# Local attention of the last stage: key scaling and token shift on GpSimd, query scaling inside the exponential, and new instruction orders

## The chip, the cores and the metric

The kernel runs on one core of a Trainium2 chip. The metric is the device time of one execution in microseconds (us). Five engines work on a core, each through its own instructions in order and each waiting on semaphores of the others: TensorE (PE in the profile; PEld are its weight loads), VectorE (DVE), ScalarE (ACT), GpSimd (POOL) and SyncE (SP), which issues most DMAs.

## The reference

Two blocks follow one another over 16 sequences of 512 tokens with 128 features: retention and a mixture of experts in the first, a linear attention and a local transformer in the second. The change lies in the attention half of the local transformer alone, which has two layers (`L_DEPTH = 2`), eight heads of 64 and a window of 64 tokens:

```python
def _layer(x, wqkv, qs, ksc, wo, lg, lb, w1, b1, w2, b2):
    h = shift_token(x)                  # upper 64 features come from the token before
    q, k, v = jnp.split(h @ wqkv, 3, axis=-1)
    q = l2norm(q) * qs
    k = l2norm(k) * ksc
    q, k = rotary_xpos(q, k)            # x * cos + rotate_half(x) * sin, scaled
    o = local_attention(q, k, v)        # softmax over own window and the one before
    x = x + o @ wo
    ...                                 # then a gated feed-forward half
```

`l2norm` divides each head's 64 numbers by their norm; the rotation is linear, so that factor may be applied before or after it.

## The kernel before

All parts run one after the other in one program. The part concerned is `l1_local`, and in it the loop of `step_a`, run once for each layer. Features lie on the 128 partitions. A sequence is cut into four chunks of 128 tokens (`C = 4`), so a layer has 64 rounds of `step_a`; the first four and the last few are written out, the others stand in a hardware loop over sequences. In each engine's block `step_a` writes out that engine's instructions of a round by hand; this order is the schedule. A round is a software pipeline: chunk `at` is projected while chunk `at-1` is transposed and scored (`one`), `at-2` goes through softmax (`two`) and `at-3` is normalized and projected back (`three`).

What a chunk goes through, with the lines of the kernel before:

- Token shift (`shift_in`, L992 to L999, DVE): the chunk is copied, upper half moved by one token, into a rounded part `hs_hi` and a remainder `hs_lo`. For chunks 1 to 3 this is done a round ahead; for the first chunk of a sequence it stands at the start of its own round.
- PE makes Q, K and V in three products of three matmuls each (L44 to L46), into the PSUM banks Q, K and MIX.
- ACT squares Q and K (L894, L901), DVE sums the squares by head (`ss`, L1014), POOL clamps them and raises them to -1/2 (`rs`, L1124, L1126; 16 columns: 8 heads of Q, 8 of K).
- DVE multiplies Q and K with the cosine and sine tables (`ra`, L968, and `rb`, L969), adds both (L1025) and scales by `rs` (`qn`, L1002, one instruction for Q, one for K).
- PE transposes `qn` (L745), ACT copies the results out (`qT` L890, `kT` L898). PE makes scores for four heads at a time (L754), in two halves that share two banks.
- DVE adds the mask and takes the row maximum (L980), and negates it (`nmx`, L984). ACT takes the exponential with `nmx` as its bias and sums the rows (L880, eight per chunk, each with a small read of the accumulator).
- PE transposes the probabilities, ACT copies them (`pt`, L886), PE multiplies with the values (L769; ACT has copied V into `vt`, L909, and `vw`, L915 and L916), DVE divides by the row sums (`on`, L1042).
- PE transposes `on`, ACT copies (`oT`, L904), PE projects back (L803), DVE adds to the residual stream `xw` (L1020).

The layer's feed-forward half (`step_b`) begins when the last chunk has been added.

Of the kernel before, what the change touches and what calls it, by code (L numbers as in the profile page):

```python
# [563 lines left out]
def l1_local(nc, ctx, g, w):  # L564
# [70 lines left out]
    hs_done = sem("hs_done")  # L635
    q_mm = sem("q_mm")
# [54 lines left out]

    def heads_of(half, r):

        return [4 * half + r, 4 * half + 2 + r]
# [33 lines left out]
    def _(pe):  # L728

        for x in (q_mm, k_mm, v_mm, tq_mm, tk_mm, slo_mm, shi_mm, pt_mm, pv_mm, ot_mm, wo_mm, t_mm, u_mm, g_mm, a_mm, f2_mm):  # L730
            pe.sem_inc(x, 1)
# [4 lines left out]
        with pe.Fori(0, L_DEPTH) as l:  # L736
# [3 lines left out]
            def step_a(i, c):  # L740
                at = base + (i * C + c)

# [5 lines left out]
                def scores(half):  # L748
                    cc = (c - 1) % C
# [9 lines left out]
                def probs_T(half):  # L759
                    transposes(R0 + 1, lambda b: pb[:, c % 2, b, :], [(k, 4 * half + k) for k in range(4)]).then_inc(pt_mm, 1)  # L760

                def values(half):
                    cc = (c - 2) % C
                    pe.wait_ge(pt_ev, (at - 2) * 2 + (half + 1 + 2 * START))
# [8 lines left out]
                one, two, three, now = (chunk_range(i, c, k) for k in (1, 2, 3, 0))  # L773
                if one:
                    pe.wait_ge(qnq_done, at + START)
                    pe.wait_ge(v_ev, at + START)
                    transposes(MIX, lambda b: qn[:, 0, b * P:(b + 1) * P], [(b, b) for b in range(4)]).then_inc(tq_mm, 1)
                if now:
                    pe.wait_ge(hs_done, at + (1 + START))
                    pe.wait_ge(sq_done, at + START)  # L780
                    pe.wait_ge(ab_done, at + START)
                    split_matmul(pe, bank[:, Q, :], (hs_hi[:, c % 2, :], hs_lo[:, c % 2, :]), (w_qkv_hi[:, 0, :], w_qkv_lo[:, 0, :])).then_inc(q_mm, 1)
                if one:
                    pe.wait_ge(qn_done, at + START)
                    pe.wait_ge(tq_ev, at + START)
                    transposes(MIX, lambda b: qn[:, 1, b * P:(b + 1) * P], [(b, b) for b in range(4)]).then_inc(tk_mm, 1)
                if now:
                    split_matmul(pe, bank[:, K, :], (hs_hi[:, c % 2, :], hs_lo[:, c % 2, :]), (w_qkv_hi[:, 1, :], w_qkv_lo[:, 1, :])).then_inc(k_mm, 1)
                if three:
                    pe.wait_ge(on_done, at + (START - 2))  # L790
                    pe.wait_ge(res_done, at + (START - 3))
                    transposes(R0, lambda b: on[:, b * P:(b + 1) * P], [(b, b) for b in range(4)]).then_inc(ot_mm, 1)
                if two:
                    pe.wait_ge(elo_done, at + (START - 1))
                    pe.wait_ge(pt_ev, (at - 2) * 2 + 2 * START)
                    probs_T(0)
                if now:
                    pe.wait_ge(tk_ev, at + START)
                    split_matmul(pe, bank[:, MIX, :], (hs_hi[:, c % 2, :], hs_lo[:, c % 2, :]), (w_qkv_hi[:, 2, :], w_qkv_lo[:, 2, :])).then_inc(v_mm, 1)
                if three:  # L800
                    pe.wait_ge(ot_ev, at + (START - 2))
# [3 lines left out]
                if one:  # L805
                    pe.wait_ge(tk_ev, at + START)
                    pe.wait_ge(mhi_done, at + (START - 1))
                    scores(0).then_inc(slo_mm, 1)
                if two:
                    pe.wait_ge(on_done, at + (START - 2))  # L810
                    values(0)
                    pe.wait_ge(ehi_done, at + (START - 1))
                    probs_T(1)
                if one:
                    pe.wait_ge(mlo_done, at + START)
                    scores(1).then_inc(shi_mm, 1)
                if two:
                    values(1).then_inc(pv_mm, 1)
# [43 lines left out]
    def _(act):  # L862
        for x in (sq_done, tq_ev, tk_ev, v_ev, elo_done, ehi_done, ot_ev, hn_done):
# [4 lines left out]
        with act.Fori(0, L_DEPTH) as l:  # L868
# [4 lines left out]
            def step_a(i, c):  # L873
                at = base + (i * C + c)
                one, two, three, now = (chunk_range(i, c, k) for k in (1, 2, 3, 0))

                def exps(half, lag, wait, done):
                    act.wait_ge(wait, at + (START + 1 - lag))
# [3 lines left out]
                    a.then_inc(done, 1)  # L882

# [1316 lines left out]
```

## Time and profile before

| what | us |
|---|---|
| median of 3 runs (lowest to highest) | 4351.72 (4350.93 to 4360.17) |
| the profiled execution | 4355.18 |
| its span, first to last instruction | 4353.4 |
| rounds of `step_a` in layer 0, from the first shift to the last addition to `xw` | 727.56 |
| the same in layer 1 | 727.11 |
| one sequence, four rounds, in the middle of layer 0 | 44.37 |

Over the whole span PE is busy for 83%, DVE for 78%, ACT for 69%, POOL for 33%. These are means over stages with different limits, so the rows below are taken from the stage that is changed. The profile follows the chain of waits back only through the last microseconds, in the output stage, and says nothing of this one. In a timeline a row gives the start, the length, the engine, the line and operation, output and inputs, and in brackets how long the engine had sat idle and what released it. Instructions that follow each other on an engine can overlap: the step from one start to the next is then shorter than the length.

### The profile page before, as it was taken

Reading aid. Unit: us, or ns where it says so; the run is one execution under the profiler, and the core shown is the slowest. Engines: PE = TensorE matmul, PEld = TensorE weight load, DVE = VectorE, ACT = ScalarE, POOL = GpSimd, SP = SyncE. Lnnn points to the kernel's source line nnn. Section 1 sums busy time; section 2 is a strip of 40 time slices with the busy share of each in tenths; the row PEclk is TensorE's granted clock in tenths of the full one; section 3 lists DMA queues with packets and bytes.
Section 4 is the critical chain, followed back from the end, with each engine's and each line's share of the span. In section 5 each row is a group of like instructions: output and inputs, shape, how many; then the busy total and the mean of one; then the engine's idle time right before and its main releaser. Section 6 shows DMA issues by size and latency. Waiting matters only on the chain. (4 is left out here: it accounts for less than half of the span.)

```text
span 4353.4 us, 93251 instructions
## 1 busy us (share of the span) xinstructions
PE 3593.9 (83%) x25712; PEld 2468.9 (57%) x25713; DVE 3400.2 (78%) x11666; ACT 3009.4 (69%) x6253; POOL 1423.1 (33%) x1501
## 2 busy tenths in 40 slices
PE   7998458289999999999999757787878777878887
PEld 5776358145555555555555446666665566666655
DVE  6887335468888888888888669898987798998966
ACT  2332335389898989989899657777773477777744
POOL 2322430624443344444344332222221222222212
PEclk9999679599999999999999879999999999999998
DMA  0000212100000000000000000000000000000001
GB/s 30 11 10 7 106 57 57 42 3 3 5 7 0 8 1 7 2 6 2 5 5 0 1 22 0 0 0 0 0 0 11 6 1 0 0 0 0 0 0 39
DMA packets 62056, 49.36 MB, mean 11 GB/s; under 512 B 8749, under 2 KB 54770, under 8 KB 61810
## 3 DMA queue, kind: packets, MB, share of 16 engines
q1 hardware_dynamic: 57842, 39.70, 3.0%
q0 software_dynamic: 4096, 8.40, 0.6%
q8 instruction: 36, 0.59, 0.1%
q14 instruction: 82, 0.67, 0.1%
HBM read 30.24 MB, written 17.83 MB: 11 GB/s over the span
## 5 line engine op out<-in xcount | busy, mean ns | idle before, releaser
L293 PE MATMUL bank<-a_hid,a_w_f 128*128 128x512 f32 x1024 | 481.1, 592 | 0.0
L350 ACT ACTIVATE a_hid<-bank,a_cols 128x512 f32<-128x512 f32 x512 | 349.5, 687 | 101.4 <-PE bank L46 99.8
L880 ACT ACTIVATE l_pb<-l_sm,l_nmx 128x128 f32<-128x128 f32 x1024 | 398.2, 391 | 6.4 <-DVE l_nmx L984 3.3
L401 DVE TENSOR_SCALAR a_xn<-bank,a_mv,a_rstd 128x128 f32<-128x128 f32 x1024 | 349.9, 404 | 59.1 <-POOL a_rstd L482 50.8
L1126 POOL TENSOR_TENSOR l_rs<-l_ss,l_mhalf 128x16 f32<-128x16 f32 x128 | 375.2, 2931 | 10.6
L480 POOL TENSOR_SCALAR a_ve<-a_mv 128x4 f32<-128x4 f32 x256 | 58.4, 228 | 935.9 <-DVE a_mv L75 925.5
L1124 POOL TENSOR_SCALAR l_ss<-l_ss 128x16 f32<-128x16 f32 x128 | 32.2, 252 | 1011.0 <-DVE l_ss L1014 1011.0
L745 PE MATMUL bank<-ident_sb,l_qn 128*128 128x128 f32 x1024 | 180.4, 304 | 181.1 <-DVE l_qn L1002 174.2
L44 PE MATMUL bank<-l_w_qkv_lo,l_hs_hi 128*128 128x512 f32 x384 | 205.3, 535 | 110.5 <-DVE l_hs_lo L999 110.5
L70 DVE BATCH_NORM_STATS2 a_st<-bank 128x6 f32<-128x128 f32 x1024 | 224.2, 282 | 67.7 <-issue 37.5
L482 POOL TENSOR_TENSOR a_rstd<-a_ve,a_mhalf 128x4 f32<-128x4 f32 x256 | 265.4, 1037 | 21.3
L745 PEld LDWEIGHTS bank<-ident_sb,l_qn 128*128 128x128 f32 x1024 | 123.7, 153 | 248.4 <-DVE l_qn L1002 194.7
L44 PE MATMUL bank<-a_x_lo,a_w_f_hi 128*128 128x512 f32 x512 | 262.5, 513 | 0.9 <-ACT a_hid L350 0.9
L293 PEld LDWEIGHTS bank<-a_hid,a_w_f 128*128 128x128 f32 x1024 | 183.8, 189 | 134.1 <-issue 92.1
L968 DVE TENSOR_TENSOR l_ra<-bank,l_tab 128x512 f32<-128x512 f32 x256 | 174.8, 683 | 91.9 <-ACT l_sq L894 91.9
L980 DVE CUSTOM_DVE_ANT_0 l_sm<-bank,l_band 128x128 f32<-128x128 f32 x1024 | 235.8, 287 | 9.2 <-PE bank L754 3.0
L886 ACT COPY l_pt<-bank 128x512 f32<-128x512 f32 x256 | 152.5, 596 | 97.0 <-PE bank L745 97.0
L255 PEld LDWEIGHTS bank<-ident_sb,a_xn 128*128 128x128 f32 x1024 | 128.1, 142 | 158.8 <-issue 115.9
L46 PE MATMUL bank<-a_x_hi,a_w_f_hi 128*128 128x512 f32 x512 | 202.4, 395 | 0.0
L45 PE MATMUL bank<-a_x_hi,a_w_f_lo 128*128 128x512 f32 x512 | 201.0, 392 | 0.0
L316 PE MATMUL bank<-xw_all,a_w_qkv 128*128 (+1 forms) x256 | 144.7, 648 | 62.6 <-ACT a_re L371 61.2
L880 ACT ACTIVATION_READ_ACCUMULATOR l_pb<-l_sm,l_nmx 128x1 f32 x1024 | 192.6, 188 | 0.0
(286 smaller groups left out, 11136.4 us busy)
## 6 DMA issues: line engine op xcount, KB each, us to landing
x_sorted<-nr_zeros SPq DMA_DIRECT2D x8, 576.0 KB, 6.6
ex_xin<-x_sorted SPq DMA_DIRECT2D x72, 64.0 KB, 1.8
y_sorted<-ex_yo SPq DMA_DIRECT2D x72, 64.0 KB, 1.6
l_xt<-in_L_attn_hidden_states SPq DMA_DIRECT2D x64, 64.0 KB, 1.8
a_w_f<-in_L_attn_Wf SPq DMA_DIRECT2D x16, 256.0 KB, 2.7
out_x<-n_xn SPq DMA_DIRECT2D x16, 256.0 KB, 2.3
ex_w<-in_L_ffn_W SPq DMA_DIRECT2D x8, 256.0 KB, 4.3
l_w_qkv<-in_L_ffn_wqkv SPq DMA_DIRECT2D x2, 768.0 KB, 4.3
```

The source lines that it names most:

```text
L44: pe.matmul(out, lhs[0], rhs[1], start=True, stop=False)
L45: pe.matmul(out, lhs[1], rhs[0], start=False, stop=False)
L46: return pe.matmul(out, lhs[0], rhs[0], start=False, stop=True)
L70: last = dve.bn_stats(stats[:, c, :], x[:, c, :])
L293: mm = pe.matmul(bank[:, F, :], w_f2[:, f, :], hid[:, f, :], start=(f == 0), stop=(f == FT - 1))
L350: act.activation(hid[:, f, :], bank[:, H + f % 2, :], ACT.Gelu_apprx_tanh, bias=col_f1(in_block[FF], f)).then_inc(h_done, 1)
L401: last = dve.tensor_scalar(dst[:, c, :], tiles(src)[:, c, :], mv[:, i, c, 0:1], rstd[:, i, c:c + 1], ALU.subtract, ALU.mult)
L482: pool.tensor_tensor(rstd[:, i, :], ve[:, i, :], mhalf[:, :], ALU.pow).then_inc(rs_s, 1)
L745: mm = pe.transpose(bank[:, bk, j * P:(j + 1) * P], src(b), ident[:, :])
L880: a = act.activation(pb[:, (c + lag) % 2, h, :], sm[:, h, :], ACT.Exp, bias=nmx[:, h:h + 1], accum_out=psum[:, (c + lag) % 2, h:h + 1])
L980: x = dve.tensor_tensor_reduce(sm[:, h, :], bank[:, S0 + r, j * P:(j + 1) * P], allowed, 1.0, MASKED * 2, ALU.add, ALU.max, mx[:, h:h + 1])
L1126: pool.tensor_tensor(rs[:, :], ss[:, :], mhalf[:, :], ALU.pow).then_inc(rs_done, 1)
```

## The change

Seven things are done at once in `step_a`; all else is untouched.

1. Key scaling goes from DVE to POOL: `kn = ra[K] * rs[K]`, 128x512.
2. Query scaling is dropped. PE transposes the unscaled rotated query; the factor becomes the `scale` operand of the exponential on ACT (`exp(rs * s + nmx)`), and DVE forms `nmx = -mx * rs` in one instruction.
3. The power is taken in two instructions of 8 columns, K's first, Q's in the next round behind `kn`. `rs` has a place for each chunk.
4. The token shift: DVE copies a whole sequence, shifted, into `y` once (two copies, in the last round of the sequence before); POOL makes `hs_hi` and `hs_lo` from it with one cast and one subtraction of 128x128 per chunk, a round ahead for every chunk, the first of a sequence too.
5. All four engines have a new order within a round.
6. The second half of the scores and of the values, the first half of the exponentials and the division by the row sums come a round later than before, the addition to `xw` too (lag 4).
7. DVE's and POOL's last sequence is written out behind the loop (`last_apart`), since the shift for a next sequence is missing there.

ACT around its exponentials, in the written-out rounds. Before, from the copy of `oT` on:

```order
L904 COPY l_oT<-bank 128x512
L885 ISA
L886 COPY l_pt<-bank 128x512
L909 COPY l_vt<-bank 128x512
L878 REGISTER_ALU
L880 ACTIVATE l_pb,l_psum<-l_sm,l_nmx 128x128 x4
L885 REGISTER_ALU
L886 COPY l_pt<-bank 128x512
L915 COPY l_vw<-bank 64x512
L916 COPY l_vw<-bank 64x512
L880 ACTIVATE l_pb,l_psum<-l_sm,l_nmx 128x128 x4
```

After, from the copy of `kT` on:

```order
L934 COPY l_kT<-bank 128x4x128
L936 REGISTER_ALU
L937 COPY l_oT<-bank 128x512
L905 ACTIVATE l_pb,l_psum<-l_sm,l_nmx,l_rs 128x128 x4
L943 COPY l_vw<-bank 64x512
L944 COPY l_vt<-bank 128x512
L911 ISA
L913 COPY l_vw<-bank 64x512
L915 ISA
L916 COPY l_pt<-bank 128x512
L918 REGISTER_ALU
L905 ACTIVATE l_pb,l_psum<-l_sm,l_nmx,l_rs 128x128 x4
```

Before, each half of the exponentials (L880 x4) is followed at once by the copy `pt` of those probabilities, which PE must transpose in between. Now V's copies and the window copy of the next round (L943, L944, L913) stand there.

POOL in the loop. Before, one round:

```order
L1121 ISA
L1122 REGISTER_ALU
L1124 TENSOR_SCALAR l_ss<-l_ss 128x16
L1125 REGISTER_ALU
L1126 TENSOR_TENSOR l_rs<-l_ss,l_mhalf 128x16
```

After, one round:

```order
L1142 ISA
L1144 REGISTER_ALU
L1146 TENSOR_TENSOR l_kn<-l_ra,l_rs 128x512
L1148 TENSOR_TENSOR l_rs<-l_ss,l_mhalf 128x8
L1134 CAST l_hs_hi<-l_y 128x128
L1135 REGISTER_ALU
L1136 TENSOR_TENSOR l_hs_lo<-l_y,l_hs_hi 128x128
L1154 REGISTER_ALU
L1156 TENSOR_SCALAR l_ss<-l_ss 128x16
L1157 REGISTER_ALU
L1158 TENSOR_TENSOR l_rs<-l_ss,l_mhalf 128x8
```

POOL had the clamp and one power; it now has in addition the product `kn`, a second power and the two instructions of the token shift.

DVE where a sequence ends. Before, from `on` of the last round to the first rotation of the next sequence:

```order
L1042 TENSOR_TENSOR l_on<-bank,l_rsum 128x512
L526 UNCONDITIONAL_BRANCH
L526 ISA
L992 ISA
L992 COPY l_hs_hi<-xw_all 64x128
L993 ISA
L993 COPY l_hs_hi<-xw_all 64x127
L995 MEMSET l_hs_hi 64x1
L996 MEMSET l_hs_lo 64x1
L997 REGISTER_ALU
L998 TENSOR_TENSOR l_hs_lo<-xw_all,l_hs_hi 64x128
L999 TENSOR_TENSOR l_hs_lo<-xw_all,l_hs_hi 64x127
```

After, in the last round of a sequence (the two copies into `y` stand there alone, the other three rounds lack them):

```order
L1013 SCALAR_TENSOR_TENSOR l_nmx<-l_mx,l_rs 128x4
L1031 REGISTER_ALU
L986 ISA
L986 COPY l_y<-xw_all 64x512
L987 ISA
L987 COPY l_y<-xw_all 64x511
L1035 REGISTER_ALU
L1038 TENSOR_TENSOR l_on<-bank,l_rsum 128x512
L998 TENSOR_TENSOR l_ra<-bank,l_tab 128x512
L999 TENSOR_TENSOR l_rb<-bank,l_tab 128x512
L998 TENSOR_TENSOR l_ra<-bank,l_tab 128x512
```

The shift of a sequence's first chunk stood ahead of its first rotation; it is replaced by two copies ahead of `on`, a round earlier, and the rest is POOL's.

A round in its new order on PE and DVE, with what each step waits for in brackets (`now` is chunk `at`, `one` is `at-1` and so on; a semaphore counts the chunk of its step unless another is named):

```
PE   now    product(Q)                       [hs; sqq and rq of at-1]
     two    scores(1)                        [mlo]
     one    transposes of ra[Q]              [sm, v_ev, vw]
     three  values(1)                        [pt_ev of half 1]
     now    product(K)                       [sqk and rk of at-1]
     two    transposes of probabilities, 0   [elo]
     one    transposes of kn                 [qn, tq_ev]
     three  transposes of on                 [on]
     two    values(0)                        [pt_ev of half 0; on of at-3]
     one    scores(0)                        [tk_ev; mhi of at-2]
     now    product(V)                       [tk_ev of at-1]
     three  back projection                  [ot_ev]
     two    transposes of probabilities, 1   [ehi]
DVE  one    ra + rb                          [rk]
     four   addition to xw                   [wo]
     three  reciprocal of the row sums       [ehi]
     two    masked_max(1)                    [shi]
            (c = 3: the two copies into y)
     three  on                               [pv]
     now    rotate(Q), rotate(K), ss         [sqq; sqk and qn of at-1; rs of at-1]
     one    masked_max(0)                    [slo]
```

The diff, cut to its core:

```diff
-def chunk_loop(eng, step, depth):
+def chunk_loop(eng, step, depth, last_apart=False):
...
-    with eng.Fori(1, B) as i:
+    with eng.Fori(1, B - 1 if last_apart else B) as i:
         for c in range(C):
             step(i, c)
+    if last_apart:
+        for c in range(C):
+            step(B - 1, c)
...
+    def did(j):
+
+        return j + (START + 1)
...
-                        a = act.activation(pb[:, (c + lag) % 2, h, :], sm[:, h, :], ACT.Exp, bias=nmx[:, h:h + 1],
-                                           accum_out=psum[:, (c + lag) % 2, h:h + 1])
...
+                        a = act.activation(pb[:, c % 2, h, :], sm[:, h, :], ACT.Exp, bias=nmx[:, h:h + 1], scale=rs[:, cc, h:h + 1],
+                                           accum_out=psum[:, c % 2, h:h + 1])
...
+            def shifted_tokens(n):
+                dve.tensor_copy(y[0:64, :], xw[0:64, n, :])
+                dve.tensor_copy(y[64:P, 1:T], xw[64:P, n, 0:T - 1]).then_inc(ys_done, 1)
...
-                    dve.tensor_scalar(nmx[:, 4 * half:4 * half + 4], mx[:, 4 * half:4 * half + 4], -1.0, None, ALU.mult).then_inc(neg_done, 1)
...
+                    dve.scalar_tensor_tensor(out=nmx[:, part], in0=mx[:, part], scalar=-1.0, in1=rs[:, cc, part], op0=ALU.mult, op1=ALU.mult).then_inc(neg_done, 1)
...
-                    scaled(0).then_inc(qnq_done, 1)
-                    scaled(1).then_inc(qn_done, 1)
...
+            def shift_in(c, j):
+
+                cols_of, p = slice(c * P, (c + 1) * P), c % 2
+                pool.wait_ge(v_mm, did(j - 2))
+                apart(pool, g)
+                pool.tensor_copy(hs_hi[:, p, :], y[:, cols_of]).then_inc(hs_hi_done, 1)
+                pool.wait_ge(hs_hi_done, did(j))
+                pool.tensor_tensor(hs_lo[:, p, :], y[:, cols_of], hs_hi[:, p, :].bitcast(F32), ALU.subtract).then_inc(hs_done, 1)
...
+                if chunk_range(i, c, 1):
+                    pool.wait_ge(rsk_done, did(at - 1))
+                    pool.wait_ge(sm_done, did(at - 1))
+                    pool.wait_ge(tk_mm, did(at - 2))
+                    apart(pool, g)
+                    pool.tensor_tensor(kn[:, :].rearrange("p (h d) -> p h d", d=L_DH), ra[:, 1, :].rearrange("p (h d) -> p h d", d=L_DH),
+                                       rs[:, c1, L_HEADS:].unsqueeze(2).broadcast_to([P, L_HEADS, L_DH]), ALU.mult).then_inc(qn_done, 1)
+                    pool.tensor_tensor(rs[:, c1, 0:L_HEADS], ss[:, 0:L_HEADS], mhalf[:, 0:L_HEADS], ALU.pow).then_inc(rs_done, 1)
...
-                    pool.tensor_tensor(rs[:, :], ss[:, :], mhalf[:, :], ALU.pow).then_inc(rs_done, 1)
...
+                    pool.tensor_tensor(rs[:, c, L_HEADS:], ss[:, L_HEADS:], mhalf[:, 0:L_HEADS], ALU.pow).then_inc(rsk_done, 1)
```

## Rows read from the trace of the kernel before

**Rows 1.** busy time by stretch: first layer's chunk rounds, then one sequence of four rounds
```profile
core 0: us, PE busy (x) PEld busy (x) DVE busy (x) ACT busy (x) POOL busy (x), PEclk, DMA share, GB/s
2549.67:3277.23 727.56, 569.78 (x6464) 446.38 (x6464) 643.23 (x2145) 557.33 (x1649) 203.68 (x128) 0.95 0.00 0
...
2863.96:2908.33 44.37, 35.26 (x405) 27.63 (x405) 40.18 (x135) 34.73 (x104) 12.72 (x8) 0.96 0.00 0
```

**Rows 2.** timeline of DVE at two sequences' begin: start, length, engine, line, names, idle
```profile
2863.96 0.69 DVE L968 TENSOR_TENSOR l_ra<-bank,l_tab 128x512 f32<-128x512 f32 x1 [2.60 <-ACT l_sq L894]
...
2908.33 0.69 DVE L968 TENSOR_TENSOR l_ra<-bank,l_tab 128x512 f32<-128x512 f32 x1 [2.60 <-ACT l_sq L894]
```

**Rows 3.** timeline of ACT, one undisturbed round and the next sequence's begin
```profile
2879.64 0.59 ACT L886 COPY l_pt<-bank 128x512 f32<-128x512 f32 x1 [0.74 <-PE bank L745]
...
2881.44 0.40 ACT L880 ACTIVATE l_pb<-l_sm,l_nmx 128x128 f32<-128x128 f32 x1
...
2881.84 0.39 ACT L880 ACTIVATE l_pb<-l_sm,l_nmx 128x128 f32<-128x128 f32 x1
...
2885.38 0.60 ACT L901 ACTIVATE l_sq<-bank 128x512 f32<-128x512 f32 x1
2885.88 0.58 ACT L904 COPY l_oT<-bank 128x512 f32<-128x512 f32 x1
...
2889.84 0.59 ACT L886 COPY l_pt<-bank 128x512 f32<-128x512 f32 x1 [0.75 <-PE bank L745]
...
2907.54 0.60 ACT L894 ACTIVATE l_sq<-bank 128x512 f32<-128x512 f32 x1 [4.15 <-PE bank L46]
```

**Rows 4.** timeline of PE, the same round and the next sequence's begin
```profile
2882.59 0.66 PE L745 MATMUL bank<-ident_sb,l_qn 128*128 128x128 f32 x4 [1.53 <-DVE l_qn L1002]
...
2885.99 0.48 PE L44 MATMUL bank<-l_w_qkv_lo,l_hs_hi 128*128 128x512 f32 x1
...
2886.77 1.05 PE L803 MATMUL bank<-l_oT,l_w_o 128*128 128x128 f32 x8
...
2891.04 0.22 PE L769 MATMUL bank<-l_vt,l_pt 128*64 128x64 f32 x1
...
2905.78 0.79 PE L44 MATMUL bank<-l_w_qkv_lo,l_hs_hi 128*128 128x512 f32 x1 [3.04 <-DVE l_hs_lo L999]
```

**Rows 5.** timeline of DVE, the same undisturbed round
```profile
2879.61 1.22 DVE L1025 TENSOR_TENSOR l_ra<-l_ra,l_rb 128x1024 f32<-128x1024 f32 x1
2880.74 0.21 DVE L992 CAST l_hs_hi<-xw_all 64x128 fp32r x1
...
2881.84 1.30 DVE L1002 TENSOR_TENSOR l_qn<-l_ra,l_rs 128x512 f32<-128x512 f32 x2
...
2883.05 0.28 DVE L980 CUSTOM_DVE_ANT_0 l_sm<-bank,l_band 128x128 f32<-128x128 f32 x1
```

**Rows 6.** instructions of line L1078: ns min/median/max, first and last start
```profile
L1078 DVE COPY l_y<-xw_all x32: 424/424/425, 3279.0 to 4287.4; 64x511 f32 x26, 64x511 f32<-64x511 f32 x6
```

**Rows 7.** groups of ACT: count, busy us, mean ns, idle before
```profile
L1640 ACT ACTIVATE n_xn<-bank,n_shift,n_rstd 128x128 f32<-128x128 f32 x128 | 47.9, 459 | 36.4 <-POOL n_shift L1555 28.0 <-DMA out_x<-n_xn 7.4
...
L1419 ACT ACTIVATE l_sg<-bank,l_cols 128x128 f32<-128x128 f32 x128 | 40.0, 363 | 43.4 <-PE bank L1361 43.4
```

**Rows 8.** groups of POOL, same columns
```profile
L1126 POOL TENSOR_TENSOR l_rs<-l_ss,l_mhalf 128x16 f32<-128x16 f32 x128 | 375.2, 2931 | 10.6
...
L497 POOL TENSOR_TENSOR a_y<-a_att,xw_all 128x512 f32<-128x512 f32 x128 | 162.9, 1273 | 32.2 <-ACT a_att L358 32.2
...
L1510 POOL TENSOR_TENSOR l_rs<-l_sv,l_mhalf 128x8 f32<-128x8 f32 x64 | 104.7, 1636 | 5.3
```

**Rows 9.** instructions of line L1134 on POOL: ns min/median/max
```profile
L1134 POOL TENSOR_TENSOR l_tab<-l_tab,l_qks x4: 717/741/2122, 2545.4 to 3412.8; 128x256 f32<-128x256 f32 x4
```

**Rows 10.** instructions of line L1025 on DVE: ns min/median/max
```profile
L1025 DVE TENSOR_TENSOR l_ra<-l_ra,l_rb x128: 1216/1219/1226, 2557.2 to 4135.6; 128x1024 f32<-128x1024 f32 x128
```

**Rows 11.** timeline of POOL, the power beside that line
```profile
2877.73 2.93 POOL L1126 TENSOR_TENSOR l_rs<-l_ss,l_mhalf 128x16 f32<-128x16 f32 x1
```

More of the change, by code:

```diff
@@ L741, in step_a @@
                 at = base + (i * C + c)
+                now, one, two, three = (chunk_range(i, c, k) for k in range(4))
                 def transposes(bk, src, blocks):
@@ L746, in transposes, with product, scores @@
                     return mm
-                def scores(half):
-                    cc = (c - 1) % C
+                def product(bk, k):
+                    return split_matmul(pe, bank[:, bk, :], (hs_hi[:, c % 2, :], hs_lo[:, c % 2, :]), (w_qkv_hi[:, k, :], w_qkv_lo[:, k, :]))
+                def scores(half, cc):
                     apart(pe, g)
@@ L757, in scores, with values @@
                     return mm
[L759 to L764, printed above, removed]
+                def values(half, cc):
                     apart(pe, g)
@@ L783, in step_a @@
-                if one:
[L784 to L788, printed above, removed]
+                if now:
+                    pe.wait_ge(hs_done, did(at))
+                    pe.wait_ge(sqq_done, did(at - 1))
+                    pe.wait_ge(rq_done, did(at - 1))
+                    product(Q, 0).then_inc(q_mm, 1)
@@ new lines, in step_a @@
+                if two:
+                    pe.wait_ge(mlo_done, did(at - 2))
+                    scores(1, (c - 2) % C).then_inc(shi_mm, 1)
+                if one:
+                    pe.wait_ge(sm_done, did(at - 1))
+                    pe.wait_ge(v_ev, did(at - 1))
+                    pe.wait_ge(vw_done, windows_moved(l, *chunk_of(i, c, 1)))
+                    transposes(MIX, lambda b: ra[:, 0, b * P:(b + 1) * P], [(b, b) for b in range(4)]).then_inc(tq_mm, 1)
+                if three:
+                    pe.wait_ge(pt_ev, half_did(at - 3, 1))
+                    values(1, (c - 3) % C).then_inc(pv_mm, 1)
@@ L804, in step_a @@
                     mm.then_inc(wo_mm, 1)
[L805 to L808, printed above, removed]
                 if two:
[L810 to L818, printed above, removed]
+                    pe.wait_ge(ehi_done, did(at - 2))
+                    pe.wait_ge(pt_ev, half_did(at - 2, 0))
+                    transposes(R0 + 1, lambda b: pb[:, c % 2, b, :], [(k, 4 + k) for k in range(4)]).then_inc(pt_mm, 1)
             pe.wait_ge(wa_in, (l + 1) * 32)
@@ L874, in step_a, with exps @@
                 at = base + (i * C + c)
-                one, two, three, now = (chunk_range(i, c, k) for k in (1, 2, 3, 0))
-                def exps(half, lag, wait, done):
-                    act.wait_ge(wait, at + (START + 1 - lag))
+                now, one, two, three = (chunk_range(i, c, k) for k in range(4))
+                def exps(half):
+                    cc = (c - 2) % C
                     for h in range(4 * half, 4 * half + 4):
-                        a = act.activation(pb[:, (c + lag) % 2, h, :], sm[:, h, :], ACT.Exp, bias=nmx[:, h:h + 1],
-                                           accum_out=psum[:, (c + lag) % 2, h:h + 1])
-                    a.then_inc(done, 1)
@@ L899, in step_a @@
-                if now:
-                    act.wait_ge(k_mm, at + 2)
-                    act.activation(sq[:, 1, :], bank[:, K, :], ACT.Square).then_inc(sq_done, 1)
+                    act.wait_ge(k_mm, did(at))
+                    act.activation(sq[:, 1, :], bank[:, K, :], ACT.Square).then_inc(sqk_done, 1)
+                if two:
+                    act.wait_ge(pt_mm, half_did(at - 2, 0))
+                    act.copy(pt[:, 0, :, :], bank[:, R0 + 1, :].rearrange("p (h q) -> p h q", h=4)).then_inc(pt_ev, 1)
@@ L957, in _ @@
             sbase = l * B
+            def shifted_tokens(n):
+                dve.tensor_copy(y[0:64, :], xw[0:64, n, :])
+                dve.tensor_copy(y[64:P, 1:T], xw[64:P, n, 0:T - 1]).then_inc(ys_done, 1)
             def step_a(i, c):
                 at = base + (i * C + c)
-                one, two, three, now = (chunk_range(i, c, k) for k in (1, 2, 3, 0))
+                now, one, two, three, four = (chunk_range(i, c, k) for k in range(5))
                 def rotate(bk, qk):
```

223 lines of the change are left out of this document (116 added, 107 removed).

## The prediction

> **What bounds the kernel now.** I read the busy time by stretch first, because shares of the whole span mix stages. The rounds of one layer take 727.56 us, and one sequence of four rounds in the middle takes 44.37 us, in which DVE is busy for 40.18, PE for 35.26, ACT for 34.73 and POOL for 12.72 [rows 1]. So 16 sequences make 16 x 44.37 = 709.9, and 17.7 us of a layer are its filling and draining. DVE is the bound, with a gap of about 4 us per sequence.
>
> The timeline of DVE shows where that gap is: at each sequence's first rotation DVE sits idle for 2.60 us until ACT has squared Q [rows 2]. ACT had waited 4.15 us for Q [rows 3], and PE 3.04 us for the remainder `hs_lo` that DVE makes at the start of that round [rows 4]. It is one stall: a new sequence's first shift stands behind the old one's last work on DVE.
>
> Between these stalls a round takes 10.20 us (the copy L886 starts at 2879.64 and at 2889.84 [rows 3]), and in it DVE goes from one instruction to the next [rows 5]. ACT waits there: 0.74 and 0.75 us for the transposes of the probabilities it has just made [rows 3]. PE waits 1.53 us for DVE's scaled query [rows 4].
>
> **The change part by part.** I work out each engine's load per sequence after the change; the round will settle at the highest of them, or at the longest ring of handoffs.
>
> DVE. The two scalings step from 2881.84 to 2883.05, 1.21 us a round, 4.84 a sequence. The shift steps from 2880.74 to 2881.84, 1.10 a round, 4.40 a sequence [rows 5]. Added are two copies into `y` per sequence; the feed-forward half makes the same ones, 0.42 us for one [rows 6], so 0.84. The new `nmx` is one small instruction for another and costs nothing; DVE's spare 5 us below ACT cover it. 40.18 - 4.84 - 4.40 + 0.84 = 31.8 us.
>
> ACT. The copies and squares stay in number, and so do the 32 exponentials of a sequence, but each now reads its scale from a tile as well as its bias. Two groups of the same 128x128 shape bound that: with a bias alone 363 ns, with bias and scale 459 ns [rows 7]. So 96 ns each, 32 x 0.096 = 3.1 us. Upper load: 34.73 + 3.1 = 37.8. The lower one: when an instruction is queued behind another it starts earlier than the end of its forerunner (L904 starts 0.50 us after L901, which lasts 0.60 [rows 3]); if six of the ten copies and squares of a round, those behind a wait today, come to save 0.10 each, an estimate, that is 2.4 a sequence and leaves 35.4. ACT is the highest load either way.
>
> PE. Its work is the same. From its first transpose after the wait at 2882.59 to the end of the last matmul of the round at 2891.26 are 8.67 us [rows 4], waits within included, so at most 34.7 a sequence: below ACT, but near.
>
> POOL. The two powers of 8 columns cost 1.64 us each by the same operation in the retention stage; one of 16 columns costs 2.93 today [rows 8], and with the clamp a round is 12.72 / 4 = 3.18 now [rows 1]. So powers and clamp rise to 3.53. `kn` has no row of its own: a sum of 128x512 takes 1.27 [rows 8], a product with a broadcast factor over half of that width 0.72, but 2.12 in its first execution [rows 9]. I take 1.27, the same width; bounds 0.7 and 4.2 (twice 2.12). Cast and subtraction of 128x128 cost at most 0.72 each by that 128x256 row; I take 0.7 for both, bounds 0.3 and 1.4. Together 5.5 us a round, 22 a sequence, far below ACT. POOL issues no DMA in these rounds, and SP only waits for the last addition, so no queue is moved past.
>
> Waits that the new order adds. Behind `kn` on POOL stand the second power, the shift and the clamp. `kn` waits for the sum L1025 and the key's power. Counted from the end of DVE's reduction: clamp 0.25 and power 1.64 with two handoffs end at about 2.3 us; masked_max(0), at most four times 0.28, and the sum, 1.13 from its start to the next [rows 5], end at 2.2. A handoff I take as 0.2: ACT's square ends at 2908.14 [rows 3] and DVE starts at 2908.33 [rows 2]. So neither side waits long, `kn` ends at 3.7, the query's power at 5.4 and the shift at 6.2. DVE needs the power again only at its next reduction, some 7 us later, and PE needs the shift only a round on. If POOL came late, PE's transposes of `kn` would hold everything behind them on PE.
>
> ACT's handoffs. Wherever ACT now needs what PE makes of ACT's own result, something stands in between. After the exponentials of half 1 come both V copies and the window copy, about 1.8 us, while PE needs 0.66 for the transposes [rows 4] and two handoffs: the stalls of 0.74 should go. The tightest place is `kT`, then scores(0) and V, then the V copies: ACT has `oT` and four exponentials in between, 0.50 + 4 x (0.40 + 0.096) = 2.5 us; PE needs 0.2 + 0.7 for the scores (sixteen small matmuls, taken as long as the four transposes of 0.66) + 0.78 (V starts at 2885.99, the next at 2886.77 [rows 4]) + 0.2 = 1.9. It holds with 0.6 to spare.
>
> The ring through DVE, from one square of Q to the next: square 0.6, two rotations of two instructions 4 x 0.69 = 2.8 [rows 2], reduction 1.2 (over as many elements as L1025), masked_max(0) 1.1, sum 1.1, transposes 0.7, copy 0.6, four handoffs 0.8: at most 8.9 us a round, 35.6 a sequence. It stays below ACT. The first shift of a sequence is made a round ahead, so nothing of the 4.15 us stall remains in this ring.
>
> The sum. ACT's load lies between 35.4 and 37.8, and waits that I can't see may add up to 0.25 a round, 1.0 a sequence: 35.4 to 38.8. I take 37.5, near the 37.8 that the row gives. Saved: 32 sequences x (44.37 - 37.5) = 220 us. Filling and draining are chains of the same steps; the sequence-wide copies ahead of the first chunk and the extra round cost, I estimate, 2 us a layer (-3 to +6), 4 in all. 4355.2 - 220 + 4 = 4139 for an execution like the profiled one; it lies 3.5 us above the median, so 4136 for the median.
>
> One rule speaks against the change, from the Trainium skill. The row first: DVE's sum L1025, which has two inputs in SBUF, took 1216 to 1226 ns in all 128 executions [rows 10], with POOL's power running beside it (2877.73 to 2880.66 [rows 11] against 2879.61 to 2880.83 [rows 5]). The page "GPSIMD Engine Reference", section "Key points", says that GpSimd shares its SBUF interfaces with VectorE and contends with VectorE instructions that have two SBUF inputs or run in a two-port mode. By the row the price is nothing; but the power reads 16 columns, and `kn` reads 512. What the rule would do is the third case below.
>
> **The rivals.**
>
> *Handoffs keep the round at today's 10.2 us.* Only the stall at sequence boundaries would go: 4 x 10.2 = 40.8, saved 32 x 3.57 = 114, time 4242. For it: four engines that wait for each other seldom run at the highest load, and PE has only 0.7 us a round to spare below ACT. Against it: DVE, the engine that sets 10.2 today, loses 2.3 us a round, and the handoffs above have room.
>
> *The stall at the boundary stays in another form,* at 4.15 us a sequence, since POOL's first shift waits for copies that DVE makes late in the last round: 37.5 + 4.15 = 41.65, saved 87, time 4269. Against it: the copies stand ahead of `on` in DVE's new order, more than half a round before PE needs the result.
>
> *DVE is blocked while POOL reads.* If DVE stood still during `kn`, cast and subtraction, 2.0 us a round, its load were 31.8 + 8.0 = 39.8: saved 146, time 4210. Rows 10 and 11 speak against it, and most DVE instructions beside `kn` read only one operand from SBUF.
>
> *Slower: POOL becomes the bound.* If the power is paid by the call and not by the column (2.93 twice), `kn` costs 4.2, cast and subtraction 1.4, clamp and own waits 0.5, a round is 12.0 us, 48.0 a sequence: 4355.2 + 116 + 4 - 3.5 = 4472. It is slower from 11.1 us of POOL work a round on, twice what I count. The 8-column row of 1.64 and the later executions of L1134 at 0.72 speak against it.
>
> **How the numbers follow.** ACT as the bound 0.70, with its own range of 4069 (35.4) to 4178 (38.8). Handoffs at 10.2 us: 0.14. Blocked DVE: 0.05. A stall that stays: 0.05. POOL as the bound: 0.04. The remaining 0.02 is a change within 0.2%, if handoffs cost nearly all of what is gained; 0.2% is about what a measurement of this kernel can tell, as the three runs lie that far apart. So faster 0.94, same 0.02, slower 0.04. The range must take in the blocked DVE and about half of the handoff case and may leave out a little below: 4075 to 4235.
>
> **What would show it.** In the changed profile a sequence should take 36 to 39 us, with ACT busy for more than nine tenths of it and hardly idle before L886's successors; exponentials near 0.49 us; DVE busy about 32 us with gaps before the rotations; `kn` near 1.3 us and POOL below 60%; no PE wait for `hs_lo`. A step is wrong if the exponentials keep 0.39 us (then ACT's load is nearer 35 and the time nearer 4080), if PE shows waits for `kn`, if L1025 grows beyond 1.23 us, or if ACT still waits for PE each round. The whole is wrong if a sequence takes over 40 us.

## The result, and the profile after

| | before | after |
|---|---|---|
| median (lowest to highest), us | 4351.33 (4349.96 to 4360.17), 4 runs | 4089.41 (4085.91 to 4093.60), 4 runs |
| ratio, 95% interval | 1 | 0.9394 (0.9378 to 0.9411) |
| profiled execution, us | 4355.18 | 4088.55 |

The kernel is 262 us faster, 47 us more than the forecast of 4136; the range of 4075 to 4235 holds it.

The busy time by stretch, of the rounds of layer 0, those of layer 1, and one sequence in the middle (same columns as [rows 1]):

```profile
2544.76:3143.03 598.27, 554.86 (x6464) 425.45 (x6464) 518.30 (x1761) 571.94 (x1649) 338.25 (x384) 0.99 0.00 0
3295.38:3893.25 597.87, 553.89 (x6464) 424.46 (x6464) 518.34 (x1761) 571.91 (x1649) 338.29 (x384) 0.99 0.00 0
2860.49:2896.75 36.26, 34.31 (x407) 26.34 (x405) 32.41 (x112) 35.62 (x104) 21.08 (x25) 1.00 0.00 0
```

Read the last row against [rows 1]: a sequence takes 36.26 us where it took 44.37, and the fullest engine has changed. DVE falls from 40.18 to 32.41, ACT rises to 35.62, which is 98% of the stretch. 32 x 8.11 = 259.5 us of the 266.6 between the two profiled executions are these sequences. Filling and draining is 598.27 - 16 x 36.26 = 18.1 a layer (17.6 before). The other 8 us lie in stages that the change doesn't touch. Executions differ there by that much: the profiled ones of the changed kernel and of its variants below reach the first copy into `y` anywhere between 2538.6 and 2550.2 us.

TensorE's granted clock in this stretch rose as well, from 0.96 to 1.00. In the kernel before, PE sat idle for 3.04 us at a sequence's start [rows 4], and behind that it was granted half its clock, 1.2 of 2.4 GHz:

```profile
2905.78:2908.90 3.12, 3.12 (x9) 2.56 (x10) 0.57 (x1) 1.18 (x2) 0.00 (x0) 0.50 0.00 0
```

The three matmuls of Q took 1.44 us there, from their start at 2905.78 to the start of PE's next step; an equal product took 0.78 in the round before (2885.99 to 2886.77 [rows 4]). So about 0.7 us of ACT's wait of 4.15 was the lower clock. It goes with the stall, which the forecast had priced as a whole.

ACT's timeline, one round, with exponentials that repeat left out:

```profile
2869.62 0.59 ACT L944 COPY l_vt<-bank 128x512 f32<-128x512 f32 x1
2870.11 0.59 ACT L916 COPY l_pt<-bank 128x512 f32<-128x512 f32 x1
2870.59 0.50 ACT L905 ACTIVATE l_pb<-l_sm,l_nmx,l_rs 128x128 f32<-128x128 f32 x1
...
2871.07 0.49 ACT L905 ACTIVATE l_pb<-l_sm,l_nmx,l_rs 128x128 f32<-128x128 f32 x1
...
2872.51 0.58 ACT L922 COPY l_qT<-bank 128x512 f32<-128x512 f32 x1
2872.97 0.60 ACT L926 ACTIVATE l_sq<-bank 128x512 f32<-128x512 f32 x1
2873.93 0.60 ACT L928 ACTIVATE l_sq<-bank 128x512 f32<-128x512 f32 x1 [0.35 <-PE bank L46]
2874.42 0.58 ACT L931 COPY l_pt<-bank 128x512 f32<-128x512 f32 x1
2874.89 0.60 ACT L934 COPY l_kT<-bank 128x512 f32<-128x512 f32 x1
...
2877.90 0.58 ACT L943 COPY l_vw<-bank 64x512 f32<-64x512 f32 x1
2878.49 0.59 ACT L944 COPY l_vt<-bank 128x512 f32<-128x512 f32 x1
```

The waits of 0.74 and 4.15 us of [rows 3] are gone; one of 0.35 is left, in one round of four. Look at the starts: copies of 0.58 to 0.60 follow each other at 0.46 to 0.49, since a queued one starts before its forerunner ends, and exponentials of 0.49 at 0.48. Around the copies of 64 partitions nothing overlaps: L944 starts 0.59 after L943, at its end. The other three rounds hold no wait of ACT at all: they are 9.13 us of such steps.

DVE's timeline, at the branch of its loop and in the next two rounds, and POOL's in the same stretch:

```profile
2869.69 0.16 DVE L1013 SCALAR_TENSOR_TENSOR l_nmx<-l_mx,l_rs 128x4 f32<-128x4 f32 x1
2870.30 1.23 DVE L1017 TENSOR_TENSOR l_ra<-l_ra,l_rb 128x1024 f32<-128x1024 f32 x1 [0.45 <-issue]
...
2876.10 1.21 DVE L1048 TENSOR_REDUCE l_ss<-l_sq 128x16 f32<-128x1024 f32 x1
...
2883.20 0.69 DVE L998 TENSOR_TENSOR l_ra<-bank,l_tab 128x512 f32<-128x512 f32 x1 [1.08 <-ACT l_sq L926]
```

```profile
2871.85 1.04 POOL L1146 TENSOR_TENSOR l_kn<-l_ra,l_rs 128x512 f32<-128x512 f32 x1 [0.83 <-DVE l_ra L1017]
2872.85 1.64 POOL L1148 TENSOR_TENSOR l_rs<-l_ss,l_mhalf 128x8 f32<-128x8 f32 x1
2874.45 0.29 POOL L1134 CAST l_hs_hi<-l_y 128x128 fp32r<-128x128 f32 x1
2874.82 0.46 POOL L1136 TENSOR_TENSOR l_hs_lo<-l_y,l_hs_hi 128x128 fp32r<-128x128 f32 x1
2877.51 0.25 POOL L1156 TENSOR_SCALAR l_ss<-l_ss 128x16 f32<-128x16 f32 x1 [2.23 <-DVE l_ss L1048]
2877.84 1.67 POOL L1158 TENSOR_TENSOR l_rs<-l_ss,l_mhalf 128x8 f32<-128x8 f32 x1
2879.90 1.04 POOL L1146 TENSOR_TENSOR l_kn<-l_ra,l_rs 128x512 f32<-128x512 f32 x1 [0.39 <-DVE l_ra L1017]
```

DVE no longer runs without a gap: in two rounds of four it waits 1.05 to 1.08 us for ACT ahead of the rotations; the round with the copies into `y` and the round of the branch have no such wait. Once a sequence it waits 0.45 us for nothing that the profile shows, where its loop branches back. The sum comes late by that much, POOL's `kn` waits 0.83 instead of 0.39, and in that round PE and then ACT (the 0.35 above) wait too.

Three waits, 2600 to 3100 us (what waited, for what: us in total, times, longest):

```profile
DVE l_ra L998 <- ACT l_sq L926: 28.9, 27, 1.1
...
DVE l_ra L1017 <- issue: 5.8, 13, 0.5
...
ACT l_sq L928 <- PE bank L46: 4.6, 13, 0.4
```

In these 500 us there are 55 rounds, so 27 waits are about two in four. Within a round, who waits for whom has turned round: DVE, which ran without a gap [rows 5], now waits for ACT.

### The profile page after: what moved, and what is told of

Read it like the earlier page. It is cut to its first block and busy times, and to the rows that moved or that the text cites. A ratio compares the mean times of both kernels' runs of the same rounds, so it can differ in the third digit from the quotient of the medians.

```text
span 4086.8 us, 93996 instructions
## 1 busy us (share of the span) xinstructions
PE 3554.1 (87%) x25712; PEld 2418.1 (59%) x25713; DVE 3150.4 (77%) x10898; ACT 3040.4 (74%) x6253; POOL 1693.7 (41%) x2013
## 5 line engine op out<-in xcount | busy, mean ns | idle before, releaser
L905 ACT ACTIVATE l_pb<-l_sm,l_nmx,l_rs 128x128 f32<-128x128 f32 x1024 | 495.8, 499 | 0.0
L1158 POOL TENSOR_TENSOR l_rs<-l_ss,l_mhalf 128x8 f32<-128x8 f32 x128 | 213.4, 1667 | 10.7
L1148 POOL TENSOR_TENSOR l_rs<-l_ss,l_mhalf 128x8 f32<-128x8 f32 x128 | 210.7, 1646 | 0.0
L44 PE MATMUL bank<-l_w_qkv_lo,l_hs_hi 128*128 128x512 f32 x384 | 191.1, 498 | 21.2 <-POOL l_hs_lo L1136 20.8
L905 ACT ACTIVATION_READ_ACCUMULATOR l_pb<-l_sm,l_nmx,l_rs 128x1 f32 x1024 | 207.5, 203 | 0.0
L788 PE MATMUL bank<-l_vw,l_pt 128*64 128x64 f32 x2048 | 170.3, 226 | 39.0 <-ACT l_pt L931 37.2
L788 PEld LDWEIGHTS bank<-l_vw,l_pt 128*64 128x64 f32 x2048 | 138.4, 137 | 85.9 <-issue 85.9
```

The lines of the kernel that those rows point to most:

```text
L44: pe.matmul(out, lhs[0], rhs[1], start=True, stop=False)
L788: mm = pe.matmul(bank[v * L_WIN:(v + 1) * L_WIN, O, h], pt[:, half, k, v * L_WIN:(v + 1) * L_WIN], values_of[:, cc, h], start=True, stop=True)
L905: a = act.activation(pb[:, c % 2, h, :], sm[:, h, :], ACT.Exp, bias=nmx[:, h:h + 1], scale=rs[:, cc, h:h + 1], accum_out=psum[:, c % 2, h: ...
L1148: pool.tensor_tensor(rs[:, c1, 0:L_HEADS], ss[:, 0:L_HEADS], mhalf[:, 0:L_HEADS], ALU.pow).then_inc(rs_done, 1)
L1158: pool.tensor_tensor(rs[:, c, L_HEADS:], ss[:, L_HEADS:], mhalf[:, 0:L_HEADS], ALU.pow).then_inc(rsk_done, 1)
```

## The experiments

The theory after the result: ACT's own work sets the sequence, and everything that lengthens or shortens it moves the time until the next engine is full, PE at some 34 us. The main rival: a ring of handoffs sets the round, and ACT only looks full. Times are medians; the kernel before ran beside each group at 4351.7 to 4356.6. The kernel after was measured with the result alone, so a distance of a few us from it is as uncertain as that spread. In each windows row that follows, the columns are those of [rows 1], for four rounds in the middle of layer 0.

**One part alone: the first chunk's shift made early.** In the kernel before:

```diff
-                    if c == 0:
+                    if c == 0 and isinstance(i, int) and i == 0:
...
+                elif now and not (isinstance(i, int) and i == B - 1):
+                    shift_in(0, at + START, i + 1)
```

> The kernel before with one part of the change alone: VectorE makes the first chunk's token shift of a sequence in the last round of the sequence before, instead of in the round that needs it. Theory (a sequence before had two costs, a stall of about 4 us at its first round and, behind it, VectorE's load of 40.2 us): the sequence falls from 44.4 to 40.4-41.4 us, so the time by 32 x 3.0 to 4.0 = 95 to 128 us, to 4223-4256. Rival 1 (the stall returns at another place of the ring of waits): under 20 us gained, 4330-4350. Rival 2 (VectorE's load did not matter, the stall was all): 200 us and more gained, below 4150.

Measured: 4250.54, ratio 0.9765 (0.9749 to 0.9781).

```profile
2828.12:2868.99 40.87, 33.77 (x406) 26.28 (x405) 39.90 (x134) 34.87 (x104) 12.74 (x8) 1.00 0.00 0
```

As the theory had it: the stall of [rows 2], the lower clock behind it included, was worth 3.5 us a sequence, and what is left is DVE's load, 39.90 of 40.87. This small edit alone gives 101 us of the 262.

**All moves, but the old orders.** GpSimd scales and shifts, the scale stands in the exponential, the first shift is early; the orders and lags are those of the kernel before, with the moved work fitted in at one place. A piece of it on PE, against the kernel after (the second half's values come last in the round again, and a chunk earlier):

```diff
-                if three:
-                    pe.wait_ge(pt_ev, half_did(at - 3, 1))
-                    values(1, (c - 3) % C).then_inc(pv_mm, 1)
...
+                if two:
+                    values(1).then_inc(pv_mm, 1)
```

> All parts of the change that move work (key scaling and token shift on GpSimd, two powers, scale in the exponential, the first chunk's shift made early), with the engines' orders and the lags of the kernel before. Theory (with the old orders ScalarE waits for TensorE and VectorE in each round, some 1.5 us of them, so that freeing VectorE gives only a part): 39.5-41.5 us a sequence, 4197-4261. Rival (only VectorE's load and the first round's stall counted, the orders did nothing): 36-37 us a sequence, 4080-4115.

Measured: 4290.09, ratio 0.9857 (0.9841 to 0.9874).

```profile
2828.89:2870.87 41.98, 33.27 (x407) 26.46 (x406) 33.19 (x111) 36.96 (x104) 21.18 (x25) 1.00 0.00 0
```

ACT's waits in one of these rounds:

```profile
2841.85 0.59 ACT L902 COPY l_kT<-bank 128x512 f32<-128x512 f32 x1 [0.32 <-PE bank L749]
...
2847.38 0.59 ACT L890 COPY l_pt<-bank 128x512 f32<-128x512 f32 x1 [0.74 <-PE bank L749]
```

The rival (only DVE's load counted) falls, and the theory's side is right, but its 39.5 to 41.5 was too low. DVE has 6.7 us a sequence less to do than in the run before this one, and the sequence is 1.1 us longer. ACT with its waits for PE sets the round here: 36.96 busy and 4 x (0.74 + 0.32) = 4.2 us of waits make 41.2 of 41.98. In both waits PE answers a result that ACT has just delivered: the transposes of `kn`, which PE begins when ACT has copied `qT`, and those of the probabilities. So in this placement, the only one that was run, relieving DVE without the new orders lost against the early shift alone.

**The scale operand taken away.** A constant stands in its place, so the kernel leaves the query's factor out of the exponentials.

```diff
-  a = act.activation(pb[...], sm[...], ACT.Exp, bias=nmx[:, h:h + 1], scale=rs[:, cc, h:h + 1],
+  a = act.activation(pb[...], sm[...], ACT.Exp, bias=nmx[:, h:h + 1], scale=1.0e-3,
...
```

> The changed kernel with a constant in place of the pointer scale of the exponentials: the query factor is left out of the computation. Theory (ScalarE's own work sets the 36.3 us of a sequence, and the second pointer operand costs each of 32 exponentials 0.10 us, 3.1 us a sequence): 98 us less, stopped by TensorE's 34.3 us of busy time a sequence at the latest, so 63 to 98 us less, 3990-4026. Rival 1 (a ring of waits across the engines sets the round, and ScalarE only looks full): under 15 us gained, 4075-4090. Rival 2 (TensorE or the ring is next at some 35 us): 30 to 60 us less, 4030-4060.

Measured: 4034.91, ratio 0.9269 (0.9253 to 0.9285), 54 us below the kernel after.

```profile
2824.28:2858.92 34.64, 33.22 (x405) 26.56 (x406) 32.31 (x110) 33.02 (x104) 21.06 (x25) 1.00 0.00 0
```

ACT's load falls by 35.62 - 33.02 = 2.6 us, so the operand costs 2.6 / 32 = 0.08 us an exponential, and the sequence by 1.62. The rival of the ring (under 15 us) falls. The theory's amount was too large on two counts: the operand's price, and the floor, which is 34.6 and not 34.3; rival 2 named it.

**The window copies taken from ACT.** The two copies into `vw` become DMAs from `vt`, issued by GpSimd:

```diff
-   act.copy(vw[0:L_WIN, c1 + 1, :], bank[L_WIN:P, MIX, :]).then_inc(vw_done, 1)
...
-   act.copy(vw[L_WIN:P, c, :], bank[0:L_WIN, MIX, :])
...
+   pool.dma_start(vw[L_WIN:P, c1, :], vt[0:L_WIN, c1, :]).then_inc(vw_done, 16)
+   if c1 < C - 1:
+       pool.dma_start(vw[0:L_WIN, c1 + 1, :], vt[L_WIN:P, c1, :]).then_inc(vw_done, 16)
```

> The changed kernel with the two window copies of each chunk taken from ScalarE and made by DMAs within SBUF, issued by GpSimd between its query power and its shift; TensorE waits for them a round later. Theory (ScalarE is the bound): ScalarE loses 7 copies of 0.6 us a sequence, 4.2 us, and TensorE's 34.3 us of work become the bound, 34.4-35.2 us a sequence: 34 to 60 us less, 4029-4055. Rival 1 (the ring of waits and not ScalarE's load sets the round): 4075-4095. Rival 2 (issuing a DMA takes GpSimd 1 us or more, so that the shift and the key's power come late and TensorE waits for them): slower than the changed kernel, above 4095.

Measured: 4034.05, ratio 0.9267 (0.9253 to 0.9282), 55 us below the kernel after.

```profile
2821.69:2856.17 34.48, 33.29 (x405) 26.59 (x406) 32.35 (x110) 31.61 (x97) 25.08 (x32) 1.00 0.12 27
```

GpSimd at the DMA, then its shift:

```profile
2823.17 0.62 POOL L1150 DMA_DIRECT2D l_vw<-l_vt  x1
2823.80 0.30 POOL L1132 CAST l_hs_hi<-l_y 128x128 fp32r<-128x128 f32 x1
```

The theory holds: ACT loses 4.0 us, the sequence 1.8, and PE is the fullest engine at 33.29 of 34.48. Issuing costs GpSimd 0.62 us, which it has to spare. This edit also lets PE wait for the windows a round later; the one with the constant leaves PE's order and waits alone. Two different ways of relieving ACT stop at nearly the same place, which is what a bound by ACT with another engine close behind looks like. That this engine is PE is argued from its load and not shown: no run gave PE less to do.

**Key scaling back on DVE.**

```diff
-   pool.tensor_tensor(kn[...], ra[:, 1, :]..., rs[:, c1, L_HEADS:]..., ALU.mult).then_inc(qn_done, 1)
+   dve.tensor_tensor(kn[...], ra[:, 1, :]..., rs[:, (c - 1) % C, L_HEADS:]..., ALU.mult).then_inc(qn_done, 1)
```

> The changed kernel with the key's scaling back on VectorE, straight behind the sum (0.61 us there in the kernel before, 1.04 us on GpSimd). VectorE's load goes from 32.4 to 34.8 us a sequence. Theory (ScalarE's 36.3 us bound, VectorE has 3.9 us of idle time): no change by more than 15 us, 4075-4105. Rival (VectorE's order and not its load sets the round, its 1.05 us waits ahead of the rotations are the path): each round 0.6 us longer, 32 x 2.4 = 77 us more, 4150-4170.

Measured: 4110.65, ratio 0.9442 (0.9427 to 0.9458), 21 us above the kernel after.

```profile
2827.11:2863.96 36.85, 34.19 (x405) 26.31 (x404) 34.77 (x115) 35.85 (x104) 17.38 (x21) 1.00 0.00 0
```

A miss by 6 us on the theory's 15, far from the rival's 77. ACT is still the fullest. Of DVE's 2.1 us outside its work, 0.43 are the branch and 4 x 0.2 DVE's wait for its own sum ahead of `kn`, 0.2 in each round; only 0.31 is a wait for ACT: DVE is close to full as well. The theory had counted on DVE's 3.9 us of idle time as if every round had its share, but most of it were the two waits of 1.05 and 1.08. From one copy `qT` to the next, the rounds that held these stay at 9.13 us; the other two grow, from 8.39 to 8.9 and from 9.61 to 9.70.

**Key scaling and shift back on DVE.** The same edit, and the cast and subtraction of `shift_in` on DVE ahead of the rotations.

```diff
+                if chunk_range(i, c, -1):
+                    shift_chunk((c + 1) % C, at + 1)
                 if now:
                     dve.wait_ge(sqq_done, did(at))
```

> The changed kernel with both the key's scaling and the token shift (cast and subtraction) back on VectorE; orders, lag, scale in the exponential and the two powers stay. VectorE then has 32.4 + 2.4 + about 4.4 = 39.2 us of work a sequence. Theory (whichever engine has most work sets the sequence, and with the new orders VectorE is it again): 39.2-40.0 us a sequence, 94 to 120 us more than the changed kernel, 4183-4210. Rival (the new orders do not carry it, and waits as in the kernel before come back): 41 us a sequence and more, above 4240. Rival 2 (ScalarE stays the bound): within 20 us of the changed kernel, below 4110.

Measured: 4155.75, ratio 0.9543 (0.9528 to 0.9558), 66 us above the kernel after.

```profile
2819.60:2858.01 38.41, 33.74 (x406) 26.56 (x405) 36.22 (x123) 36.09 (x103) 14.50 (x12) 1.00 0.00 0
```

DVE in one of its rounds:

```profile
2835.99 0.69 DVE L1031 TENSOR_TENSOR l_kn<-l_ra,l_rs 128x512 f32<-128x512 f32 x1 [0.20 <-DVE l_ra L1026]
...
2838.63 0.22 DVE L994 CAST l_hs_hi<-l_y 128x128 fp32r<-128x128 f32 x1
2838.88 0.29 DVE L996 TENSOR_TENSOR l_hs_lo<-l_y,l_hs_hi 128x128 fp32r<-128x128 f32 x1
2839.09 0.68 DVE L1007 TENSOR_TENSOR l_ra<-bank,l_tab 128x512 f32<-128x512 f32 x1
```

DVE goes from one instruction to the next again and in the whole sequence waits for no other engine, so it is the bound, as the theory had it, with ACT (36.09) close behind; but its load is 36.2 and not 39.2. I had priced the shift with 1.10 us a round, the four half-height instructions of [rows 5]; from the ready tile `y` it is two of full height, 2838.63 to 2839.09, 0.46 us. So of the gain over the early shift alone, most (4250.5 to 4155.8) comes with DVE still the bound, from the new orders, the query's scaling in the exponential and the merged shift together; moving `kn` and the shift to GpSimd adds the last 66 us. These parts were not taken apart further.

**DVE's branch moved** to ahead of the normalization and the rotations, by turning its loop body (`step_a2` is the round from the normalization on):

```diff
-            chunk_loop(dve, step_a, 4, last_apart=True)
+            def body(i):
+                for c in range(C):
+                    step_a2(i, c)
+                    if c < C - 1:
+                        step_a(i, c + 1)
+                    else:
+                        step_a(i + 1, 0)
...
```

> The changed kernel with VectorE's loop over sequences turned by a part of a round, so that its branch back comes ahead of the normalization and the rotations, where VectorE waits 1.05 us for ScalarE, and not ahead of the sum. Theory (the 0.45 us in which VectorE waits for nothing at the branch makes one round in four 0.35 us longer): 32 x 0.35 = 11 us less, 4076-4082. Rival (ScalarE's own branch or the next engine costs the round the same): no change, 4086-4093.

Measured: 4080.93 (4077.09 to 4085.46), ratio 0.9374 (0.9360 to 0.9387).

```profile
2820.64:2856.45 35.81, 34.06 (x405) 26.40 (x406) 32.40 (x110) 35.52 (x104) 21.04 (x25) 1.00 0.00 0
```

The median is 8.5 us lower, inside the theory's 4076 to 4082; the interval overlaps that of the kernel after, so the time alone doesn't prove it. The sequence, 0.45 us shorter with the same work on every engine, does show that the branch was on the path. So does the stretch from the first copy into `y` (L986) to the last addition to `xw` (L1022), which leaves out the stages ahead of it and behind it. The kernel after, then this one:

```profile
L986 DVE COPY l_y<-xw_all x32: 409/419/421, 2544.8 to 3831.3; 64x512 f32 x28, 64x512 f32<-64x512 f32 x4
L1022 DVE TENSOR_TENSOR xw_all<-bank,xw_all x128: 282/284/293, 2581.4 to 3893.0; 128x128 f32 x112, 128x128 f32<-128x128 f32 x16
```

```profile
L986 DVE COPY l_y<-xw_all x32: 409/419/421, 2550.2 to 3825.4; 64x512 f32 x28, 64x512 f32<-64x512 f32 x4
L1022 DVE TENSOR_TENSOR xw_all<-bank,xw_all x128: 282/284/292, 2586.6 to 3887.9; 128x128 f32 x112, 128x128 f32<-128x128 f32 x16
```

It falls from 1348.2 to 1337.7 us, by 10.5. The loop takes its branch 28 times in all, 14 in each layer, and not the 32 of the expectation.

**Both, and the query's transposes later.** The DMAs and the moved branch together, and then also PE's values of three chunks back ahead of the query's transposes:

```diff
+                if three:
+                    pe.wait_ge(pt_ev, half_did(at - 3, 1))
+                    values(1, (c - 3) % C).then_inc(pv_mm, 1)
                 if one:
                     pe.wait_ge(sm_done, did(at - 1))
```

> Both edits together: the window copies made by DMAs (4034.05 us alone) and VectorE's branch moved into the place where it waited (4080.93 us alone, 8.5 less than the changed kernel). Theory (with ScalarE relieved TensorE and VectorE run close together, and the round at the branch is still the long one): 6 to 14 us below 4034, 4020-4028. Rival (with ScalarE relieved VectorE no longer waits ahead of the rotations, so the branch costs the same wherever it stands): 4031-4037.

> The same with TensorE's transposes of the query put behind the second half's values of three chunks back, where before they stood ahead of them and TensorE waited 0.4 to 0.9 us a round for VectorE's sum. Theory (this wait is on the path, TensorE is the bound): 0.3 to 0.9 us a sequence less than with both edits alone, 10 to 29 us. Rival (the query's transposes come 1.1 us later, and ScalarE's copy of them, the scores behind it or VectorE's rotations wait for that): slower than with both edits alone by 5 us or more.

Measured, in this order: 4024.83, ratio 0.9243 (0.9231 to 0.9256), and 4021.42, ratio 0.9236 (0.9224 to 0.9249).

```profile
2820.83:2854.93 34.10, 33.33 (x406) 26.63 (x405) 32.38 (x111) 31.52 (x97) 25.08 (x32) 1.00 0.12 27
```

```profile
2822.35:2856.39 34.04, 32.66 (x405) 26.48 (x405) 32.27 (x111) 31.72 (x97) 25.05 (x32) 1.00 0.12 27
```

The two edits add up as expected of the first. The later transposes gain nothing that these runs can tell (0.06 us a sequence): PE's work no longer fills the stretch so tightly, 32.66, but PE now waits elsewhere, in the stretch shown for ACT's copies `pt` (0.32 and 0.34 us) and for `on` (0.52). Neither the 10 to 29 us of the theory nor the loss of the rival came. Both kernels beat the one after, by 65 and 68 us, 1.6 and 1.7%.

## Why the prediction was right, and where it was off

**The stall at a sequence's start** goes, and nothing takes its place: right. The early shift alone shows its worth.

**ACT becomes the bound:** right. Two ways of giving ACT less to do each took over 50 us off, and three rounds of four are ACT's steps without a gap.

**ACT's load, 37.5, is the term that was mis-sized.** It measured 35.62 busy, and 36.26 with waits. Going down from my 37.8: the operand costs 0.08 us and not 0.096, since I took the means of two groups [rows 7], while in a queue only the distance of the starts counts, 0.40 in [rows 3] and 0.48 now; that is 2.6 us instead of 3.1. Closer packing, once the waits are gone, gives 34.73 + 2.6 - 35.62 = 1.7 us. I had bounded it with 2.4 and then chosen a value near the bound without it, "near the 37.8 that the row gives". 32 x (37.5 - 36.26) = 39.7 us of the error are this one choice. The forecast had tied a time near 4080 to exponentials that keep their 0.39 us; the time came near 4080 although they take 0.49, because the copies pack closer.

**The rest of the error:** the two layers' filling and draining rose by 1.0 us in all and not by 4, and 8 us came from the stages outside, where I forecast none; between the medians 4.4 of these drop out (the profiled executions lay 3.5 above the median before and 0.9 below it after).

**DVE's load,** 31.8: 32.41. Its ring stayed under ACT, as worked out, with 1.05 to 1.08 us of gap ahead of the rotations in two rounds of four.

**A step that was missing:** DVE's branch. The 0.45 us stood in no term; it delays one round in four by 0.35. For 28 branches that is some 10 us; with the branch moved the stretch fell by 10.5 and the median by 8.5.

**PE** at most 34.7: 34.31. **POOL** 22: 21.08. `kn` was priced 1.27 and took 1.04 in all 128 executions:

```profile
L1146 POOL TENSOR_TENSOR l_kn<-l_ra,l_rs x128: 1042/1044/1047, 2556.2 to 3874.9; 128x512 f32<-128x512 f32 x128
...
L1017 DVE TENSOR_TENSOR l_ra<-l_ra,l_rb x128: 1215/1225/1228, 2552.9 to 3873.5; 128x1024 f32<-128x1024 f32 x128
```

Its timing came out close: `kn` ends 2880.94, 3.6 us after the reduction's end at 2877.31 (forecast 3.7), and in the round of the branch the shift ends at 2875.28, 6.5 us after that round's reduction, which ends at 2868.82 (forecast 6.2).

**ACT's handoffs** have the room that I gave them: no wait for the transposes of its own probabilities, nor for V. That is the new orders' work, as the run with the old ones shows; the forecast named the waits that should go, and did not say that without this the relief of DVE would add nothing to the early shift, as in the one placement that was run.

**The contention rule** of the Trainium skill ("GPSIMD Engine Reference", "Key points") costs nothing that this trace shows: the second row above is the sum, with two inputs in SBUF, beside GpSimd's power: median 1225 ns where it was 1219 [rows 10], and 1225 as well where `kn` and the shift were back on DVE. For `kn` itself the trace can't tell, since the sum never runs beside it: `kn` waits for the sum. What does run beside `kn`, the masked maxima with one input in SBUF, keeps its median of 286 ns. The case of a blocked DVE falls by DVE's load, 32.41 and not 39.8. The cases of a 10.2 us round and of a POOL bound fall too: rounds are 8.87 to 9.14 us from one copy `vt` to the next, and POOL is 58% busy.

## What to carry to other kernels

Count a load that is to become the bound by the distance of starts in a full queue, not by the mean durations or by a busy time that holds waits; an instruction behind another costs less than one behind a wait. Before work is moved off the fullest engine, look at what the next one waits for: here, in the one old-order kernel that was run, the moves did not pay; they paid with orders in which ACT never needs at once what PE makes of its last result. Once one engine is 98% busy, look at what it does that a DMA could do.

## What the runs showed of the hardware

A loop's branch took 0.45 us on DVE with no releaser in the profile; moved, the gap went with it (0.61 us ahead of `on`, none ahead of the sum). ACT's own came without a visible gap (from L944 at 2869.62 to L916 at 2870.11). Behind a wait of 3.04 us PE's granted clock was 0.50 where it had been 1.00, and three equal matmuls took 1.44 us instead of 0.78. A GpSimd product of 128x512 with a broadcast factor takes 1.04 us, less than the 1.27 of a sum with two full operands [rows 8]. ACT's copies of 64 partitions, moved by 64 partitions, don't overlap with their neighbours: starts are 0.6 us apart on both sides, where copies of 128 partitions start under 0.5 apart. A DMA that GpSimd issues within SBUF holds it 0.62 us (613 ns mean over 46, the second of a pair 518 over 34, from 2600 to 3000 us).
